# Graph attention, first layer: score product on GpSimd, its sum on ScalarE, end steps of the row tiles further apart

## Chip, cores, metric

One core of a Trainium2 chip. The metric is the device time of one execution in microseconds, the median of the runs shown.

## What is computed

Two graph layers over N = 8192 nodes with D = 256 features and a dense 8192 x 8192 adjacency matrix in which most entries are zero. The change is in the first one, which ends with the score that the second needs of every node (inputs @ H_v):

```python
# layer 0
Wh = (h @ W).reshape(n, H, D)                     # H = 4 heads of 64
e = leaky_relu(e_i[:, None, :] + e_j[None, :, :]) + adj_bias[:, :, None]
e = where(adj_bias == 0, -inf, e)
alpha = softmax(e, axis=1)
x = layernorm(x + elu(einsum('ijh,jhd->ihd', alpha, Wh)))
# layer 1
scores = squeeze(x @ H_v, -1)
logits = where(adj != 0, adj * scores[None, :], neg)
x = layernorm(x + softmax(logits, axis=1) @ x)
```

## The kernel before

All arithmetic is in float32. After a set-up and a projection stage, `fast_layer0` goes over 16 row blocks of 512 rows (SUP). Within a row block it goes over T = 64 chunks of 128 columns. Each engine has its own program, written out by hand, and the engines meet at semaphores only. The first and the last row block are written out apart from the loop over the 14 between them.

For one chunk `c` the engines do this:

- ScalarE and GpSimd write the outer products of heads 0 and 1 (`outer`, L934) and of head 2 (L859) into W, a ring of RING = 4 chunks. Each waits for `mm_done` of the chunk four before, so that its place in the ring is free.
- Once every two chunks (a pair) ScalarE takes |adj| and exp(adj) of a window of the matrix (`exponentiate`, L947, L948), GpSimd masks it (`mask`, L865, L867), and VectorE transposes it into PSUM (`turn`, L765). ScalarE is three pairs ahead and GpSimd two.
- VectorE weighs the chunk (`weigh`): L780 for three heads, L782 for the fourth. Ahead of it it waits for both outer products of the chunk.
- TensorE multiplies (`product`): four matmuls with V (L1014) and four for the denominators (L1016), then raises `mm_done`.

At the beginning of a row block ScalarE copies the sums of the one before out of PSUM, and TensorE waits for that.

A row block's result is finished during the next row block, as four row tiles of 128 rows (IT = 4). The end steps of tile `it` stand behind the work of fixed chunks of each engine's program: a step with start `a` comes behind chunk `a + 11 * it` (STEP = 11, function `when`). One tile's way is:

1. TensorE at chunk 4: `turn_back`, transposes the sums.
2. VectorE at 7: `normalise`, divides by the denominators.
3. GpSimd at 13: `elu_parts`, L875 to L879. It also waits until the buffers of two tiles before are free (`x1_stored`, `s_made`).
4. ScalarE at 15: `elu_exp`, L966.
5. GpSimd at 19: `residual`, L884 and L886, raises `y_made`.
6. VectorE at 17: `stats`, waits for `y_made`, then L809 and L811.
7. GpSimd at 23: `rstd`, L891 to L897.
8. ScalarE at 25: `norm`, L971, raises `x1_made`.
9. VectorE at 24: `score`, L815 (product with hv and its sum in one instruction, which shows as the main one and an accumulator read) and the copy L818 into S; raises `s_made`.
10. SP at 28: `store_x1`, in the queue that also issues the loads of the windows.

The chunk numbers are places in each engine's own program; the engines do not reach the same number at the same time. The tiles of the last row block run behind the loop, where each engine goes through the same steps in turn.

Of the kernel before, what the change touches and what calls it, by code (L numbers as in the profile page):

```python
# [7 lines left out]
ALU = mybir.AluOpType  # L8
ACT = mybir.ActivationFunctionType
AX = mybir.AxisListType  # L10

P = 128
# [501 lines left out]
NS = N // SUP  # L514
# [129 lines left out]
def fast_layer0(nc, sh, F, R, V, x, adj):  # L644
    with ExitStack() as ctx:
# [3 lines left out]
        def sb(name, shape, dt=F32):  # L649
            return ctx.enter_context(nc.sbuf_tensor("l0_" + name, shape, dt))  # L650
# [9 lines left out]
        agg, ex = sb("agg", [P, 2, D]), sb("ex", [P, 2, D])  # L660
        xin = sh.E[:, :, :].rearrange("p (b t) f -> p b (t f)", b=2)
        y = sb("y", [P, 2, D])
        st, s1, eps = sb("st", [P, 6]), sb("s1", [P, 1]), sb("eps", [P, 1])
        gT = [ctx.enter_context(nc.psum_tensor(f"l0_gT{i}", [P, 2, SUP], F32)) for i in range(2)]
        acc = [ctx.enter_context(nc.psum_tensor(f"l0_acc{i}", [P, SUP], F32)) for i in range(2)]
        den = ctx.enter_context(nc.psum_tensor("l0_den", [P, SUP], F32))
# [5 lines left out]
        ab_loaded = [sem(f"ab_loaded{h}") for h in range(H)]  # L672
        ab_used, a_taken, sums_copied, pool_passed = sem("ab_used"), sem("a_taken"), sem("sums_copied"), sem("pool_passed")
        back_made, agg_made, low_made, ex_made = sem("back_made"), sem("agg_made"), sem("low_made"), sem("ex_made")
        y_made, mv_made, rstd_made, x1_made, s_made = sem("y_made"), sem("mv_made"), sem("rstd_made"), sem("x1_made"), sem("s_made")
        xin_loaded = [sem(f"xin_loaded{i}") for i in range(2)]
        x1_stored = [sem(f"x1_stored{i}") for i in range(2)]
        eps_made, sp_passed = sem("eps_made"), sem("sp_passed")
# [82 lines left out]
        def _(dve):  # L761
# [48 lines left out]
                dve.drain()  # L810
                dve.bn_aggr(mv[:, it % 2, 0:2], st[:, :]).then_inc(mv_made, 1)  # L811

            def score(s, it):
                need(dve, x1_made, s * IT + it + 3)
                dve.tensor_tensor_reduce(out=ex[:, it % 2, :], in0=y[:, it % 2, :], in1=sh.hv[:, :], scale=1.0, scalar=0.0,  # L815
                                         op0=ALU.mult, op1=ALU.add, accum_out=s1[:, 0:1])
                dve.drain()
                dve.tensor_copy(sh.S[:, bass.ds(s * IT + it, 1)], s1[:, :]).then_inc(s_made, 1)  # L818

            def body(s, first, last):  # L820
                for c in range(T):
                    g = c // 2 + 1
                    if c == 2 * TOP_AT:
                        take_top(s)
                    if c % 2 == 0 and g < PAIRS:
                        turn(s, g)
                    elif c % 2 == 0 and not last:
                        turn(s + 1, 0)
                    weigh(s, c)
                    if c == 45:  # L830
                        grow(s)
                    if not first:
                        for start, step in ((7, normalise), (17, stats), (24, score)):
                            if when(c, start) is not None:
                                step(s - 1, when(c, start))

# [7 lines left out]
            for it in range(IT + 1):  # L844
                if it < IT:
                    normalise(NS - 1, it)
                if it >= 1:
                    stats(NS - 1, it - 1)
                    score(NS - 1, it - 1)

        @block.gpsimd
        def _(pool):
# [35 lines left out]
            def rstd(s, it):  # L888
# [7 lines left out]
                pool.drain()  # L896
                pool.tensor_scalar(mv[:, b, 3:4], mv[:, b, 3:4], -1.0, 0.0, ALU.mult, ALU.add).then_inc(rstd_made, 1)  # L897

            def body(s, first, last):
                for c in range(T):  # L900
                    outer(s, c)
                    g = c // 2 + AHEAD - 1
                    if c % 2 == 0 and g < PAIRS:
                        mask(s, g)
                    elif c % 2 == 0 and not last:
                        mask(s + 1, g - PAIRS)
                    if not first:
                        for start, step in ((13, elu_parts), (19, residual), (23, rstd)):
                            if when(c, start) is not None:
                                step(s - 1, when(c, start))  # L910

# [8 lines left out]
            for it in range(IT + 1):  # L920
                if it < IT:
                    elu_parts(NS - 1, it)
                if it >= 1:
                    residual(NS - 1, it - 1)
                    rstd(NS - 1, it - 1)

        @block.scalar
        def _(act):
# [39 lines left out]
            def norm(s, it):  # L968
# [2 lines left out]
                act.activation(y[:, b, :], y[:, b, :], ACT.Identity, bias=mv[:, b, 3:4], scale=mv[:, b, 2:3]  # L971
                               ).then_inc(x1_made, 1)

            def body(s, first, last):
                for c in range(T):
                    if c == RING - 1 and not first:
                        copy_sums(s - 1)
                    outer(s, c)
                    g = c // 2 + AHEAD
                    if c % 2 == 1 and g < PAIRS:  # L980
                        exponentiate(s, g)
                    elif c % 2 == 1:
                        if g == PAIRS:
                            raise_max(s)
                        if not last:
                            exponentiate(s + 1, g - PAIRS)
                    if not first:
                        for start, step in ((15, elu_exp), (25, norm)):
                            if when(c, start) is not None:
                                step(s - 1, when(c, start))  # L990

# [8 lines left out]
            for it in range(IT + 1):  # L1000
                if it < IT:
                    elu_exp(NS - 1, it)
                if it >= 1:
                    norm(NS - 1, it - 1)

        @block.tensor
        def _(pe):
# [386 lines left out]
```

## Time and profile before

| | |
|---|---|
| median of 3 runs | 5551.06 us (5549.02 to 5556.61) |
| the profiled execution | 5561.14 us, span 5559.4 us |
| first layer, row blocks | about 170 to 3675 us of the span |
| second layer | from about 3723 us on |
| busy over the span: TensorE, VectorE, ScalarE, GpSimd | 4964.3, 4574.5, 3369.0, 2860.2 us |
| issued transfers | 628.75 MB, mean 113 GB/s |

The shares of the whole span mix two layers. In the second GpSimd has almost nothing to do. For the first layer one reads the windows of a row block, where the busy times of all four engines stand side by side, and the groups by line for what each waits for.

### The profile page before, as it was taken

To read this page: it belongs to the slowest core of one execution; us is meant where nothing else is said; L and a number is where in the kernel's file an instruction comes from. 1 tells how busy PE (TensorE), PEld (TensorE's weight loads), DVE (VectorE), ACT (ScalarE), POOL (GpSimd) and SP (SyncE) were. 2 spreads that over 40 slices of the span, in tenths; PEclk is the share of its full clock that TensorE was granted. 3 is DMA by queue.
4 is the path that set the end of the run, shared out by engine and by line. 5 is a ranking of instruction groups with operands and counts; after the bars stand their busy time and mean duration, and the time that the engine had idled before them with its cause. 6 is when DMAs were issued, how large, how long until landed. Compare 5 with 4: busy or idle time off the path is not lost. (4 is left out here: it accounts for less than half of the span.)

```text
span 5559.4 us, 80739 instructions
## 1 busy us (share of the span) xinstructions
PE 4964.3 (89%) x25172; PEld 2316.8 (42%) x25172; DVE 4574.5 (82%) x4559; ACT 3369.0 (61%) x5056; POOL 2860.2 (51%) x2960
## 2 busy tenths in 40 slices
PE   6798889888888888898888898949999999999998
PEld 4121111111211112121121121218888888888887
DVE  4898899999999989889999899956777777677775
ACT  2676777777767777677676776734444444444443
POOL 0877778778777787787777877830000000000000
PEclk9899999999999999999999999979999999999999
DMA  7654544445444444444444454349888888888883
GB/s 199 116 100 77 95 91 82 89 78 94 89 82 90 89 82 89 90 82 89 82 91 88 82 95 86 65 81 198 167 163 162 159 162 165 160 160 162 164 159 73
DMA packets 616572, 628.75 MB, mean 113 GB/s; under 512 B 27648, under 2 KB 603776, under 8 KB 616064
## 3 DMA queue, kind: packets, MB, share of 16 engines
q1 hardware_dynamic: 616064, 622.60, 59.3%
q8 instruction: 243, 3.98, 0.3%
q14 instruction: 265, 2.17, 0.2%
HBM read 605.55 MB, written 16.92 MB: 112 GB/s over the span
## 5 line engine op out<-in xcount | busy, mean ns | idle before, releaser
L1014 PE MATMUL l_acc<-l_W,V 128*64 128x512 f32 x8192 | 2057.4, 624 | 446.6 <-DVE l_W L782 360.6
L934 ACT ACTIVATE l_W<-l_ab,fac_t 128x512 f32<-128x512 f32 x2048 | 1358.1, 712 | 973.7 <-PE l_den L1016 946.8
L780 DVE SCALAR_TENSOR_TENSOR l_W<-l_W,l_gT 128x1536 f32<-128x1536 f32 x1024 | 1781.4, 1740 | 50.9 <-issue 24.4
L1304 PE MATMUL l_acc<-l_x,l_w 128*128 128x257 f32 x8192 | 1781.6, 380 | 44.1 <-DMA l_x<-x_dram 35.0
L1304 PEld LDWEIGHTS l_acc<-l_x,l_w 128*128 128x128 f32 x8192 | 1557.6, 190 | 268.2 <-issue 35.5
L1270 ACT ACTIVATE l_w<-l_at,neg_bound,sq 128x512 f32<-128x512 f32 x1024 | 777.8, 807 | 993.5 <-PE l_acc L1304 977.3
L1014 PEld LDWEIGHTS l_acc<-l_W,V 128*64 128x64 f32 x8192 | 507.9, 139 | 1916.7 <-DVE l_W L782 977.2
L867 POOL TENSOR_TENSOR adj_ring<-adj_ring,l_shown 128x1024 f32<-128x1024 f32 x512 | 1221.1, 2385 | 79.5 <-issue 8.5
L1016 PE MATMUL l_den<-l_W,fac_z 128*32 128x512 f32 x8192 | 1120.1, 617 | 0.8 <-issue 0.6
L859 POOL TENSOR_SCALAR l_W<-l_ab,fac_t 128x512 f32<-128x512 f32 x1024 | 717.1, 704 | 579.8 <-PE l_den L1016 526.1
L1208 DVE SCALAR_TENSOR_TENSOR l_w<-l_at,l_w 128x1024 f32<-128x1024 f32 x512 | 623.7, 1218 | 456.3 <-ACT l_w L1270 456.3
L1248 POOL TENSOR_TENSOR l_mv<-l_mv,l_eps 128x1 f32<-128x1 f32 x64 | 12.3, 192 | 1662.9 <-DVE l_mv L1225 1662.9
L782 DVE SCALAR_TENSOR_TENSOR l_W<-l_ab,fac_t,l_gT 128x512 f32<-128x512 f32 x1024 | 746.3, 729 | 0.0
L765 DVE STREAM_TRANSPOSE l_gT<-adj_ring 128x1024 f32<-128x1024 f32 x512 | 644.8, 1259 | 59.1 <-POOL adj_ring L867 15.7
L1202 DVE STREAM_TRANSPOSE l_at<-adj_ring 128x1024 f32<-128x1024 f32 x512 | 631.9, 1234 | 49.2 <-issue 26.6
L865 POOL TENSOR_SCALAR l_shown<-l_shown 128x1024 f32<-128x1024 f32 x512 | 534.3, 1044 | 93.9 <-ACT adj_ring L948 52.4
L948 ACT ACTIVATE adj_ring<-adj_ring,fac_nm 128x1024 f32<-128x1024 f32 x512 | 581.0, 1135 | 0.2
L947 ACT ACTIVATE l_shown<-adj_ring 128x1024 f32<-128x1024 f32 x512 | 534.4, 1044 | 32.3 <-PEq L555 22.5
L1016 PEld LDWEIGHTS l_den<-l_W,fac_z 128*32 128x32 f32 x8192 | 163.4, 108 | 875.9 <-issue 875.6
L809 DVE BATCH_NORM_STATS2 l_st<-l_y 128x6 f32<-128x256 f32 x64 | 27.4, 428 | 194.1 <-POOL l_y L886 194.1
L948 ACT ACTIVATION_READ_ACCUMULATOR adj_ring<-adj_ring,fac_nm 128x1 f32 x512 | 96.0, 188 | 0.0
L815 DVE CUSTOM_DVE_ANT_0 l_ex<-l_y,hv 128x256 f32<-128x256 f32 x64 | 86.2, 1347 | 9.3 <-ACT l_y L971 9.3
(116 smaller groups left out, 1134.3 us busy)
## 6 DMA issues: line engine op xcount, KB each, us to landing
adj_ring<-in_adj_dram SPq DMA_DIRECT2D x1024, 512.0 KB, 8.9
f_first<-in_adj_dram SPq DMA_DIRECT2D x32, 512.0 KB, 7.2
l_ab<-a_dram SPq DMA_DIRECT2D x48, 256.0 KB, 4.2
f_x_in<-in_x_dram SPq DMA_DIRECT2D x64, 128.0 KB, 4.2
E<-in_x_dram SPq DMA_DIRECT2D x64, 128.0 KB, 10.0
x_dram<-l_y SPq DMA_DIRECT2D x64, 128.0 KB, 2.1
l_x<-x_dram SPq DMA_DIRECT2D x16, 512.0 KB, 16.2
l_xn<-x_dram SPq DMA_DIRECT2D x16, 512.0 KB, 11.4
```

The costliest lines, as they stand in the source:

```text
L765: dve.transpose(gT[g % 2][:, :, :].rearrange("p h (b i) -> p b h i", b=WB), win[:, g // WP % RING, :, g % WP * 64:(g % WP + 1) * 64].rearr ...
L780: dve.scalar_tensor_tensor(out=w, in0=w, scalar=1.0, in1=g.unsqueeze(1).to_broadcast([P, HD, SUP]), op0=ALU.max, op1=ALU.mult)
L782: dve.scalar_tensor_tensor(out=W[:, c % RING, HD, :], in0=ab[:, HD, :], scalar=F.t[:, c, HD:H], in1=g, op0=ALU.max, op1=ALU.mult).then_inc ...
L859: last = pool.tensor_scalar(W[:, c % RING, h, :], ab[:, h, :], F.t[:, c, h:h + 1], 0.0, ALU.mult, ALU.add)
L867: pool.tensor_tensor(out=part, in0=part, in1=shown[:, g % 2, :, :], op=ALU.mult).then_inc(g_made, 1)
L934: last = act.activation(W[:, c % RING, h, :], ab[:, h, :], ACT.Copy, scale=F.t[:, c, h:h + 1])
L948: act.activation(part, part, ACT.Exp, bias=nm[:, 0:1], scale=1.0, accum_out=F.sums[:, g:g + 1]).then_inc(exp_made, 1)
L1014: pe.matmul(acc[h // 2][half, :], V[:, c, h, :], W[:, c % RING, h, :], start=(c == 0), stop=(c == T - 1))
L1016: last = pe.matmul(den[h * 32:(h + 1) * 32, :], F.z[:, c, h:h + 1].to_broadcast([P, 32]), W[:, c % RING, h, :], start=(c == 0), stop=(c == ...
L1202: dve.transpose(at[:, g % RING, :].rearrange("p (h b i) -> p b h i", h=2, b=WB), win[:, k % RING, :, g % WP * 64:(g % WP + 1) * 64].rearra ...
L1270: last = act.activation(w[:, g % RING, h * SUP:(h + 1) * SUP], at[:, g % RING, h * SUP:(h + 1) * SUP], ACT.Exp, bias=sh.neg_bound[:, 0:1], ...
L1304: mm = pe.matmul(acc[b][it][:, 0:D + 1], w[:, g % RING, h * SUP + it * P:h * SUP + (it + 1) * P], X1[:, c, :], start=(c == 0), stop=(c == ...
```

## The change

The tiles' steps get other places. `residual` goes from chunk 19 to 17 on GpSimd, `stats` from 17 to 19 on VectorE, `rstd` from 23 to 25 on GpSimd, `norm` from 25 to 26 on ScalarE. The score on VectorE is gone. In its place GpSimd multiplies y by hv at chunk 28 (`score_parts`), and ScalarE sums the product over the columns with an activation that accumulates and copies the sum into S at chunk 30 (`score`). The waits follow: GpSimd's product waits for `x1_made`, ScalarE's sum for the new `parts_made`. Behind the loop the two new steps stand behind `rstd` and `norm`.

```diff
-        st, s1, eps = sb("st", [P, 6]), sb("s1", [P, 1]), sb("eps", [P, 1])
+        st, s1, eps = sb("st", [P, 6]), sb("s1", [P, 2]), sb("eps", [P, 1])
...
-            def score(s, it):
-                need(dve, x1_made, s * IT + it + 3)
-                dve.tensor_tensor_reduce(out=ex[:, it % 2, :], in0=y[:, it % 2, :], in1=sh.hv[:, :], scale=1.0, scalar=0.0,
-                                         op0=ALU.mult, op1=ALU.add, accum_out=s1[:, 0:1])
-                dve.drain()
-                dve.tensor_copy(sh.S[:, bass.ds(s * IT + it, 1)], s1[:, :]).then_inc(s_made, 1)
-
...
-                        for start, step in ((7, normalise), (17, stats), (24, score)):
+                        for start, step in ((7, normalise), (19, stats)):
...
-                    score(NS - 1, it - 1)
...
+            def score_parts(s, it):
+                b = it % 2
+                gate(pool, x1_made, s * IT + it + 3, pool_passed)
+                pool.tensor_tensor(out=ex[:, b, :], in0=y[:, b, :], in1=sh.hv[:, :], op=ALU.mult).then_inc(parts_made, 1)
+
...
-                        for start, step in ((13, elu_parts), (19, residual), (23, rstd)):
+                        for start, step in ((13, elu_parts), (17, residual), (25, rstd), (28, score_parts)):
...
+                    score_parts(NS - 1, it - 1)
...
+            def score(s, it):
+                e, b = s * IT + it, it % 2
+                need(act, parts_made, e + 1)
+                act.activation(ex[:, b, :], ex[:, b, :], ACT.Copy, accum_out=s1[:, b:b + 1])
+                act.drain()
+                act.activation(sh.S[:, bass.ds(e, 1)], s1[:, b:b + 1], ACT.Copy).then_inc(s_made, 1)
...
-                        for start, step in ((15, elu_exp), (25, norm)):
+                        for start, step in ((15, elu_exp), (26, norm), (30, score)):
...
+                    score(NS - 1, it - 1)
```

The order shows where the steps stand in a row. On VectorE, around chunks 17 to 19 of a row block in the loop, there stood before (L765 is a transpose, L780 and L782 weigh a chunk, L809 and L811 are the statistics of one tile, L799 and L801 normalise the next):

```order
L809 BN_STATS l_st<-l_y 128x6
L811 BN_AGGR l_mv<-l_st 128x2
L532 REGISTER_ALU
L765 STREAM_TRANSPOSE l_gT<-adj_ring 128x16x2x32
L532 REGISTER_ALU
L780 SCALAR_TENSOR_TENSOR l_W<-l_W,l_gT 128x1536
L782 SCALAR_TENSOR_TENSOR l_W<-l_ab,fac_t,l_gT 128x512
L532 REGISTER_ALU
L799 RECIPROCAL l_r<-l_back 128x4
L801 TENSOR_TENSOR l_agg<-l_back,l_r 128x256
```

At the same place there stands now:

```order
L799 RECIPROCAL l_r<-l_back 128x4
L801 TENSOR_TENSOR l_agg<-l_back,l_r 128x256
L532 REGISTER_ALU
L780 SCALAR_TENSOR_TENSOR l_W<-l_W,l_gT 128x1536
L782 SCALAR_TENSOR_TENSOR l_W<-l_ab,fac_t,l_gT 128x512
L809 BN_STATS l_st<-l_y 128x6
L811 BN_AGGR l_mv<-l_st 128x2
```

The statistics of a tile have moved behind `normalise` of the next tile and one more chunk.

On GpSimd, the second tile's `residual` (L884, L886) stood before behind the mask (L865, L867) of chunk 30, and the outer product (L859) of chunk 31 followed it:

```order
L865 TENSOR_SCALAR l_shown<-l_shown 128x1024
L867 TENSOR_TENSOR adj_ring<-adj_ring,l_shown 128x16x64
L884 TENSOR_SCALAR l_ex<-l_ex 128x256
L886 TENSOR_TENSOR l_y<-l_y,l_ex 128x256
L539 REGISTER_ALU
L859 TENSOR_SCALAR l_W<-l_ab,fac_t 128x512
```

Now it stands behind the mask of chunk 28, where its lines are L876 and L878 (the mask is L857 and L859, the outer product L851 in the changed kernel), with the first tile's product L894 behind it:

```order
L857 TENSOR_SCALAR l_shown<-l_shown 128x1024
L859 TENSOR_TENSOR adj_ring<-adj_ring,l_shown 128x16x64
L876 TENSOR_SCALAR l_ex<-l_ex 128x256
L878 TENSOR_TENSOR l_y<-l_y,l_ex 128x256
L894 TENSOR_TENSOR l_ex<-l_y,hv 128x256
L539 REGISTER_ALU
L851 TENSOR_SCALAR l_W<-l_ab,fac_t 128x512
```

The residual has moved two chunks forward, and three instructions instead of two stand between this mask and the outer product of chunk 29.

## Rows read from the trace of the kernel before

**Rows 1.** Windows, two stretches: us; busy by engine (instructions); TensorE's granted clock; DMA.

```profile
170.25:366.83 196.58, 186.55 (x1024) 41.33 (x1024) 189.09 (x165) 154.68 (x234) 154.14 (x130) 0.98 0.62 112
366.83:3458.22 3091.39, 2708.93 (x14496) 605.33 (x14496) 2803.06 (x2689) 2201.23 (x3346) 2370.63 (x2353) 0.96 0.46 87
```

**Rows 2.** Timeline of VectorE (DVE): start us, us, engine, line, operation, tiles.

```profile
1501.86 1.26 DVE L765 STREAM_TRANSPOSE l_gT<-adj_ring 128x1024 f32<-128x1024 f32 x1
...
1504.68 0.72 DVE L782 SCALAR_TENSOR_TENSOR l_W<-l_ab,fac_t,l_gT 128x512 f32<-128x512 f32 x1
1505.33 1.74 DVE L780 SCALAR_TENSOR_TENSOR l_W<-l_W,l_gT 128x1536 f32<-128x1536 f32 x1
1506.99 0.73 DVE L782 SCALAR_TENSOR_TENSOR l_W<-l_ab,fac_t,l_gT 128x512 f32<-128x512 f32 x1
1507.83 1.26 DVE L765 STREAM_TRANSPOSE l_gT<-adj_ring 128x1024 f32<-128x1024 f32 x1
```

**Rows 3.** Timeline of TensorE (PE) in the same stretch.

```profile
1503.99 1.07 PE L1016 MATMUL l_den<-l_W,fac_z 128*32 128x512 f32 x8
1504.98 1.94 PE L1014 MATMUL l_acc<-l_W,V 128*64 128x512 f32 x8
...
1507.85 0.65 PE L1014 MATMUL l_acc<-l_W,V 128*64 128x512 f32 x2
```

**Rows 4.** Groups by line, 366.83 to 3676 us: busy, mean ns | idle before, releasers.

```profile
L780 DVE SCALAR_TENSOR_TENSOR l_W<-l_W,l_gT 128x1536 f32<-128x1536 f32 x960 | 1670.2, 1740 | 50.1 <-issue 23.5 <-ACT l_W L934 21.8 <-POOL l_W L859 2.0
L934 ACT ACTIVATE l_W<-l_ab,fac_t 128x512 f32<-128x512 f32 x1914 | 1269.7, 712 | 937.7 <-PE l_den L1016 912.2 <-DMA l_ab<-a_dram 25.1
...
L859 POOL TENSOR_SCALAR l_W<-l_ab,fac_t 128x512 f32<-128x512 f32 x959 | 672.0, 705 | 550.2 <-PE l_den L1016 501.9 <-DMA l_ab<-a_dram 47.5
...
L948 ACT ACTIVATION_READ_ACCUMULATOR adj_ring<-adj_ring,fac_nm 128x1 f32 x476 | 89.3, 188 | 0.0
L815 DVE CUSTOM_DVE_ANT_0 l_ex<-l_y,hv 128x256 f32<-128x256 f32 x60 | 84.1, 1401 | 0.0
...
L886 POOL TENSOR_TENSOR l_y<-l_y,l_ex 128x256 f32<-128x256 f32 x60 | 44.1, 734 | 13.0 <-issue 6.2
...
L809 DVE BATCH_NORM_STATS2 l_st<-l_y 128x6 f32<-128x256 f32 x60 | 25.7, 428 | 180.5 <-POOL l_y L886 180.5
L884 POOL TENSOR_SCALAR l_ex<-l_ex 128x256 f32<-128x256 f32 x60 | 24.5, 409 | 5.2
L966 ACT ACTIVATE l_ex<-l_ex 128x256 f32<-128x256 f32 x60 | 24.1, 402 | 0.0
```

**Rows 5.** Timeline of VectorE at one score.

```profile
1589.52 2.10 DVE L815 CUSTOM_DVE_ANT_0 l_ex<-l_y,hv 128x256 f32<-128x256 f32 x1
...
1591.96 1.26 DVE L765 STREAM_TRANSPOSE l_gT<-adj_ring 128x1024 f32<-128x1024 f32 x1
```

**Rows 6.** Timeline of GpSimd (POOL): outer products, elu parts, rstd.

```profile
1505.29 0.69 POOL L859 TENSOR_SCALAR l_W<-l_ab,fac_t 128x512 f32<-128x512 f32 x1 [0.70 <-PE l_den L1016]
...
1509.61 0.71 POOL L859 TENSOR_SCALAR l_W<-l_ab,fac_t 128x512 f32<-128x512 f32 x1
...
1547.81 0.19 POOL L875 COPY fac_r<-l_r 128x4 f32 x1
...
1549.70 1.37 POOL L859 TENSOR_SCALAR l_W<-l_ab,fac_t 128x512 f32<-128x512 f32 x2
...
1618.43 0.71 POOL L859 TENSOR_SCALAR l_W<-l_ab,fac_t 128x512 f32<-128x512 f32 x1
...
1620.69 0.70 POOL L859 TENSOR_SCALAR l_W<-l_ab,fac_t 128x512 f32<-128x512 f32 x1
```

**Rows 7.** Timeline of TensorE at the beginning of a row block.

```profile
1698.25 3.68 PE L1014 MATMUL l_acc<-l_W,V 128*64 128x512 f32 x8 [6.89 <-DVE l_W L782]
```

**Rows 8.** Timeline behind the loop: GpSimd's last residual, ScalarE's norm (ACT).

```profile
3703.67 0.41 POOL L884 TENSOR_SCALAR l_ex<-l_ex 128x256 f32<-128x256 f32 x1
3703.74 0.60 ACT L971 ACTIVATE l_y<-l_y,l_mv 128x256 f32<-128x256 f32 x1 [3.38 <-POOL l_mv L897]
```

More of the change, by code:

```diff
@@ L674, in fast_layer0 @@
         back_made, agg_made, low_made, ex_made = sem("back_made"), sem("agg_made"), sem("low_made"), sem("ex_made")
-        y_made, mv_made, rstd_made, x1_made, s_made = sem("y_made"), sem("mv_made"), sem("rstd_made"), sem("x1_made"), sem("s_made")
+        y_made, mv_made, rstd_made, x1_made, parts_made, s_made = sem("y_made"), sem("mv_made"), sem("rstd_made"), sem("x1_made"), sem("parts_made"), sem("s_made")
         xin_loaded = [sem(f"xin_loaded{i}") for i in range(2)]
```

## Prediction

> **What bounds the kernel now.** Read the row blocks first [rows 1]. In the first layer the one row block without end steps of row tiles lasts 196.58 us; the next 14, each with the end steps of four row tiles, last 3091.39 / 14 = 220.81 us. So the end steps cost 24.2 us a row block, 6.06 us a tile, though few of them are long. The busy times of the same rows say where: VectorE is busy 2803 of 3091 us, TensorE's pipelined matmuls 2709, GpSimd 2371, ScalarE 2201.
>
> Next, the undisturbed order of VectorE [rows 2]: a pair of chunks (one transpose, two pairs of weighing instructions) goes from 1501.86 to 1507.83, that is 5.97 us a pair, without a gap. TensorE needs 2.87 us a chunk, 5.74 us a pair [rows 3]: its next product begins at 1507.85, 0.13 us after VectorE's last instruction of the chunk before ended (1506.99 + 0.73). The two others stand still for TensorE: of the waits in the groups by line, ScalarE's outer products (L934) wait 912.2 us for it and GpSimd's (L859) 501.9 us, because W has a ring of four chunks [rows 4]. So VectorE sets the pace, TensorE is 4% behind it as the next bound, and what VectorE spends between weighing instructions is paid in full.
>
> VectorE spends it in two places. Ahead of the statistics (L809) it stands 180.5 us in 60 tiles for GpSimd's y (L886), 3.01 us a tile [rows 4]. And the score (L815) takes 1.40 us a time in the mean [rows 4]. In the timeline one of 2.10 us starts at 1589.52 and the next instruction at 1591.96, so the step occupies VectorE for its main instruction plus 0.34 us [rows 5]; 0.19 us of that is hidden where a transpose follows, because the step from L782 to a transpose is 0.84 us against 0.65 us to the next L780 [rows 2]. That is every other tile, so the mean is 1.40 + 0.34 - 0.09 = 1.65 us a tile. Of the 6.06 us a tile, 3.01 + 1.65 are these two, and 1.4 us is left for the statistics themselves and for normalise, which stay.
>
> **The change, part by part.**
>
> *Statistics two chunks later, residual two chunks earlier.* VectorE reaches chunk 17 about 3 us before GpSimd has done the residual of its chunk 19. Afterwards the residual stands at GpSimd's chunk 17 and the statistics at VectorE's chunk 19: four chunks more, 4 x 2.98 = 11.9 us, against 3.01 us missing. The residual also needs ScalarE's exp; GpSimd's idle time ahead of L884 is 5.2 us in 60 tiles [rows 4], no more than drains, so the exp is not what is late. I take the whole wait as gone: 180.5 us. What is late next is GpSimd's share of W, below.
>
> *Score off VectorE.* 60 x 1.65 = 99 us of VectorE's time inside the row blocks. On GpSimd the product is one instruction of 128x256 with two inputs; L886 is just that, 0.734 us [rows 4], so 0.75 us a tile. On ScalarE the sum is an ACTIVATE of 128x256 like L966, 0.402 us, an accumulator read like that of L948, 0.188 us, and a copy of one column, for which the same 0.19 us is the nearest row: 0.8 to 1.0 us a tile with the drain. ScalarE waits 912 us for TensorE in these 60 tiles, 15 us a tile, so this is hidden as long as the product comes in time.
>
> A rule speaks against this move. Two-input work of 128x256 costs GpSimd 0.734 us by L886, and VectorE's L815 took 1.401 us in the mean [rows 4]. The Trainium skill, "GPSIMD Engine Reference", section 4.1 Engine selection, would leave an elementwise product on VectorE, GpSimd being about two times slower at two inputs; by it the product would cost more where it goes than where it was, and the 60 tiles would lose instead of saving 99 us. This trace does not agree in the mean, though it may for the shortest L815. As the sum here goes by which engine is waited for, I keep the 99 us; where GpSimd is the one waited for is a rival below.
>
> *GpSimd's new load.* Its pair of chunks: outer product, mask and next outer product start at 1505.29 and 1509.61, 4.32 us, plus 0.68 us for the second outer product, so 5.00 us against VectorE's 5.97 [rows 6]. Per tile it has the elu parts, 1547.81 to 1549.70, 1.89 us; rstd, 1618.43 to 1620.69 less 0.68 us of outer product, 1.58 us [rows 6]; the residual, 0.41 + 0.73 us [rows 4] with its drain about 1.4 us; and now 0.75 us. A tile's 11 chunks are 5.5 x 5.00 + 5.62 = 33.1 us on GpSimd, and 5.5 x 5.97 + 1.4 = 34.2 us on VectorE. It fits with 3% to spare, so what counts is where the steps bunch. At chunks 24 and 25 the elu parts of one tile meet rstd of the tile before, at 28 the residual of the one meets the product of the other. Let 0 be where VectorE starts the transpose for chunks 20 and 21. VectorE ends chunk 20 at 3.54 [rows 2], TensorE is done with it at 3.54 + 0.13 + 2.95 = 6.6 (2.87 us, and 0.08 us by which a chunk's last product overlaps the next), and GpSimd begins outer product 24 at 6.8 (its row at 1505.29 starts 0.23 us after TensorE's 1503.99 + 1.07) [rows 3, 6]. Then 25 at 6.8 + 4.32 + 1.89 = 13.0, 26 at 13.0 + 0.68 + 1.58 = 15.3, 28 at 20.3, and 29 at 20.3 + 4.32 + 1.4 + 0.75 = 26.8, done at 27.5. VectorE wants it at 4 x 5.97 + 3.47 = 27.35. So it is about 0.15 us late, and 0.3 us more if TensorE is not quite caught up by then; around chunks 35 to 41 the same reckoning leaves a microsecond. Two such places a row block (28 and 50): I take 0.7 us a row block, 15 row blocks, **10 us given back**. Bounds: 0, and 2.15 us for each of 60 tiles (product and moved residual both uncovered), 129 us.
>
> *The other moves.* rstd at 25 instead of 23 keeps its six chunks behind the statistics. norm at ScalarE's chunk 26 then waits some 1.3 us for rstd of GpSimd's chunk 25; behind it stands outer product 27, which has over 2 us to spare, and behind x1 stand the store at SP's chunk 28 and, behind that, window loads that wait for VectorE's chunk 30: nothing. The elu parts need the score of two tiles before: score at ScalarE's chunk 30, needed at GpSimd's chunk 35, nothing.
>
> *Row block's start.* TensorE stands 6.89 us for the copies of the sums and then runs slowly, 3.68 us where 1.94 is usual [rows 3, 7]. It stays. With 64 x 2.87 + 6.9 + about 2 us, plus four turn-backs of half a microsecond, TensorE needs 195 us a row block; VectorE will need 220.8 - 4 x 4.66 = 202.2 us. The row block without end steps says the same from the other side: 196.6 + 4 x 1.4 = 202.2 us. TensorE does not become the bound.
>
> *The last row block's tiles* run after the loop with nothing beside them. There the product of the third tile must wait for norm, which ends at 3703.74 + 0.60 = 3704.34, and stands ahead of the last residual, which begins at 3703.67 now [rows 8]: 0.7 + 0.75 us later. The last score is then 0.73 + 0.40 + 0.19 + 0.19 us instead of about 0.7 us. Together **2 us lost** (0 to 5).
>
> Sum: 180.5 + 99 - 10 - 2 = 267 us. The profiled execution took 5561.1 us (span 5559.4), 10 us above the median of the runs, 5551.06. Its 267 us off the median give **5284 us**. A difference under 0.2% (11 us) can't be told from no change.
>
> **The rivals.**
>
> *GpSimd becomes the bound* between chunks 13 and 63: its reserve of 3% is eaten by waits and each tile pays 2.15 us. Against: it now waits 502 us for TensorE [rows 4]. For: that wait is there partly because VectorE stalls, and the stalls go. 180.5 + 99 - 129 - 2 = 148 us, 5403 us. 8%. By the rule of the Trainium skill cited above ("GPSIMD Engine Reference", section 4.1) this is the likely outcome.
>
> *The wait at the statistics stays*, since y comes late for another reason than its place (exp, or the ring). Against: four chunks of distance, and 5.2 us of idle time ahead of L884. Only the score is gained: 99 - 12, 5464 us. 4%.
>
> *Slower: ScalarE stands at the head of its queue.* The score at ScalarE's chunk 30 waits for GpSimd's product, and outer product 31 stands behind it. With 0 at the transpose for chunks 26 and 27, the product ends at about 8.9, ScalarE reaches the score at 8.2, and outer product 31 is needed at 15.4; with 0.9 us of score and 1.3 us of outer product the product may come as late as 13.2. From there each microsecond is paid; 4.66 us a tile is what the change brings, so it turns at 17.9, when GpSimd runs 9 us, three chunks, behind the ring. At 10 us behind it costs 60 x 5.7 = 342 us against 280: about 5613 us. Nothing in the rows shows GpSimd so far behind. 4%.
>
> **How the numbers follow.** Forecast 84%, the rivals 8, 4 and 4%. The forecast's own range goes from no GpSimd stall and a few microseconds more off the row starts, 5551 - 289 = 5262, to half of the bound for the stalls, 5551 - 206 = 5345; I give 8 in 10 to it. All but the last rival are faster by over 0.2%, and I keep 2% for a cancelling: faster 0.94, same 0.02, slower 0.04.
>
> **What would show it.** Idle time ahead of L809 near zero; no L815; row blocks 1 to 14 at 202 to 204 us; VectorE's idle time ahead of L780 for GpSimd's outer product up from 2.0 us in 60 tiles [rows 4] to about 10; TensorE's wait for VectorE shorter. I am wrong if the idle time ahead of L780 takes over what L809 had, or if ScalarE's score waits several microseconds a tile.

## The result

The changed kernel takes **5341.0 us** in the median (5339.43 to 5346.99, four runs), the kernel before in the same comparison 5551.65 us: ratio **0.9622, 95% interval 0.9605 to 0.9638**. That is 211 us gained. Forecast were 267 us and 5284 us, with a range of 5262 to 5345. So 56 us are missing, and the time lies just inside the upper end of the range. The profiled execution of the changed kernel took 5340.84 us, span 5339.1 us; that of the kernel before was 10 us above its median.

The windows of the first layer's row block 0 and of row blocks 1 to 14, and of the second layer from its first to its last matmul (us; busy by engine PE, PEld, DVE, ACT, POOL; granted clock; DMA), in the changed kernel:

```profile
163.17:360.17 197.00, 187.31 (x1024) 41.38 (x1024) 189.09 (x165) 155.07 (x234) 153.31 (x129) 0.98 0.61 112
360.17:3210.99 2850.82, 2650.89 (x14504) 598.24 (x14504) 2718.76 (x2521) 2230.75 (x3514) 2396.11 (x2410) 0.98 0.50 94
3485.30:5316.90 1831.60, 1794.06 (x8192) 1565.07 (x8192) 1271.31 (x1313) 801.40 (x1076) 125.27 (x240) 0.99 0.83 156
```

The same window of the second layer in the kernel before:

```profile
3746.70:5537.40 1790.70, 1781.62 (x8192) 1557.56 (x8192) 1269.46 (x1313) 801.51 (x1076) 126.91 (x240) 1.00 0.86 160
```

Row blocks 1 to 14 went from 220.81 us [rows 1] to 2850.82 / 14 = 203.63 us, inside the 202 to 204 us of the forecast. The second layer, whose code the change does not touch, became 1831.6 - 1790.7 = **40.9 us longer**. The two parts, 12 us that the first layer gave less than the sum (below) and these 40.9 us, are 53 of the 56 us that are missing.

The groups by line of row blocks 1 to 15, which answer to [rows 4] (busy, mean ns | idle before, releasers):

```profile
L780 DVE SCALAR_TENSOR_TENSOR l_W<-l_W,l_gT 128x1536 f32<-128x1536 f32 x960 | 1670.0, 1740 | 47.4 <-issue 29.1 <-ACT l_W L932 17.3
L932 ACT ACTIVATE l_W<-l_ab,fac_t 128x512 f32<-128x512 f32 x1914 | 1267.4, 711 | 613.2 <-PE l_den L1022 557.5 <-issue 54.7 <-DMA l_ab<-a_dram 1.0
L851 POOL TENSOR_SCALAR l_W<-l_ab,fac_t 128x512 f32<-128x512 f32 x959 | 661.6, 695 | 282.1 <-PE l_den L1022 213.8 <-DMA l_ab<-a_dram 65.3
L894 POOL TENSOR_TENSOR l_ex<-l_y,hv 128x256 f32<-128x256 f32 x61 | 44.6, 731 | 0.7 <-ACT l_y L969 0.7
L809 DVE BATCH_NORM_STATS2 l_st<-l_y 128x6 f32<-128x256 f32 x61 | 25.5, 417 | 3.6 <-POOL l_y L878 3.6
```

The 180.5 us ahead of the statistics L809 [rows 4] are down to 3.6 us, and those lie in the one tile behind the loop. ScalarE's and GpSimd's waits for TensorE fell from 912.2 and 501.9 us to 557.5 and 213.8 us.

**Where the second layer lost it.** TensorE's timeline at the end of a pass of the second layer's loop (two row blocks to a pass), in the changed kernel:

```profile
3929.76 12.09 PE L1310 MATMUL l_acc<-l_x,l_w 128*128 128x257 f32 x55
3947.63 225.36 PE L1310 MATMUL l_acc<-l_x,l_w 128*128 128x257 f32 x1024 [5.78 <-issue]
4179.10 21.24 PE L1310 MATMUL l_acc<-l_x,l_w 128*128 128x257 f32 x89 [6.11 <-issue]
```

and in the kernel before, over more than one whole pass:

```profile
4149.67 300.49 PE L1304 MATMUL l_acc<-l_x,l_w 128*128 128x257 f32 x1385
```

Before, the matmuls run through the loop's end without a gap. Now they stand still some 6 us at each of five loop ends, and start again at a lower granted clock (windows of TensorE: us, busy, granted clock, DMA share, GB/s):

```profile
3900.00:3941.00 41.00, 41.00 (x190) 1.00 0.88 165
3947.63:3952.00 4.37, 4.37 (x10) 0.50 0.02 5
3952.00:3958.00 6.00, 6.00 (x25) 0.85 0.00 0
3958.00:3965.00 7.00, 7.00 (x34) 1.00 0.56 116
```

Behind the stall the clock is at 0.50, the 1.2 GHz level, for 4.37 us, then 0.85 in the mean for 6 us: 2.2 + 0.9 us more. With 5.8 us of stall this is 8.9 us a pass; five passes are 44 us by this one pass, against 40.9 us measured.

The stall is TensorE's branch back to the head of the loop. The sequencer's records put its length at 9.1 to 9.8 us now and at 3.3 to 3.4 us before. Two things stand near it in time. In the kernel before VectorE stalls behind its own branch, 8 us ahead of TensorE's:

```profile
4192.90 1.23 DVE L1208 SCALAR_TENSOR_TENSOR l_w<-l_at,l_w 128x1024 f32<-128x1024 f32 x1 [1.09 <-ACT l_w L1270]
4199.41 1.25 DVE L1202 STREAM_TRANSPOSE l_at<-adj_ring 128x1024 f32<-128x1024 f32 x1 [5.28 <-issue]
4200.58 1.18 DVE L1208 SCALAR_TENSOR_TENSOR l_w<-l_at,l_w 128x1024 f32<-128x1024 f32 x1
```

In the changed kernel it does not:

```profile
3929.62 1.23 DVE L1214 SCALAR_TENSOR_TENSOR l_w<-l_at,l_w 128x1024 f32<-128x1024 f32 x1 [1.09 <-ACT l_w L1276]
3930.76 1.24 DVE L1208 STREAM_TRANSPOSE l_at<-adj_ring 128x1024 f32<-128x1024 f32 x1
```

SP's window load waits for that transpose. SP's issues, before (TensorE's branch begins at 4201.18) and now (3937.90):

```profile
4203.16 1.91 SPq L548 DMA_DIRECT2D adj_ring<-in_adj_dram  x4
```

```profile
3935.65 1.91 SPq L548 DMA_DIRECT2D adj_ring<-in_adj_dram  x4
```

So the load was issued about 2 us behind TensorE's branch and is now issued 2.3 us ahead of it. Why does VectorE no longer stall? Its second-layer loop is the same 297 instructions, but the score's removal took 53 instructions out of VectorE's program ahead of it. The page of the profile counts the instruction fetches on queue 14, VectorE's among them, before and now (packets, MB, share):

```profile
q14 instruction: 265, 2.17, 0.2%
```

```profile
q14 instruction: 240, 1.97, 0.2%
```

By the packet times of the traces, a pass of the second layer's loop had five fetches on this queue before (three in the last pass), and has none now.

### The profile page after: what moved, and what is told of

It reads as the page before. It is cut to its first block and busy times, and to the rows that moved or that the text cites. A ratio compares the mean times of both kernels' runs of the same rounds, so it can differ in the third digit from the quotient of the medians.

```text
span 5339.1 us, 80859 instructions
## 1 busy us (share of the span) xinstructions
PE 4910.6 (92%) x25172; PEld 2314.2 (43%) x25172; DVE 4482.7 (84%) x4367; ACT 3403.9 (64%) x5248; POOL 2887.8 (54%) x3024
## 5 line engine op out<-in xcount | busy, mean ns | idle before, releaser
L1020 PE MATMUL l_acc<-l_W,V 128*64 128x512 f32 x8192 | 2011.3, 612 | 245.4 <-DVE l_W L782 162.3
L780 DVE SCALAR_TENSOR_TENSOR l_W<-l_W,l_gT 128x1536 f32<-128x1536 f32 x1024 | 1781.3, 1740 | 48.4 <-issue 30.0
L859 POOL TENSOR_TENSOR adj_ring<-adj_ring,l_shown 128x1024 f32<-128x1024 f32 x512 | 1221.8, 2386 | 79.5 <-issue 8.4
L1022 PE MATMUL l_den<-l_W,fac_z 128*32 128x512 f32 x8192 | 1107.2, 606 | 8.7 <-issue 8.6
L851 POOL TENSOR_SCALAR l_W<-l_ab,fac_t 128x512 f32<-128x512 f32 x1024 | 706.7, 695 | 313.6 <-PE l_den L1022 238.9
L782 DVE SCALAR_TENSOR_TENSOR l_W<-l_ab,fac_t,l_gT 128x512 f32<-128x512 f32 x1024 | 746.5, 729 | 0.0
L765 DVE STREAM_TRANSPOSE l_gT<-adj_ring 128x1024 f32<-128x1024 f32 x512 | 645.0, 1260 | 74.0 <-POOL adj_ring L859 15.7
L857 POOL TENSOR_SCALAR l_shown<-l_shown 128x1024 f32<-128x1024 f32 x512 | 532.4, 1040 | 85.8 <-ACT adj_ring L946 44.4
L189 PE MATMUL f_ps_w<-wx,f_xt 128*128 128x264 f32 x256 | 69.7, 401 | 10.0 <-ACT E L219 5.4
L1258 POOL TENSOR_TENSOR l_mv<-l_mv 128x1 f32<-128x1 f32 x64 | 70.2, 1097 | 10.6 <-issue 3.8
```

Source lines behind the costliest of these rows:

```text
L765: dve.transpose(gT[g % 2][:, :, :].rearrange("p h (b i) -> p b h i", b=WB), win[:, g // WP % RING, :, g % WP * 64:(g % WP + 1) * 64].rearr ...
L780: dve.scalar_tensor_tensor(out=w, in0=w, scalar=1.0, in1=g.unsqueeze(1).to_broadcast([P, HD, SUP]), op0=ALU.max, op1=ALU.mult)
L782: dve.scalar_tensor_tensor(out=W[:, c % RING, HD, :], in0=ab[:, HD, :], scalar=F.t[:, c, HD:H], in1=g, op0=ALU.max, op1=ALU.mult).then_inc ...
L851: last = pool.tensor_scalar(W[:, c % RING, h, :], ab[:, h, :], F.t[:, c, h:h + 1], 0.0, ALU.mult, ALU.add)
L859: pool.tensor_tensor(out=part, in0=part, in1=shown[:, g % 2, :, :], op=ALU.mult).then_inc(g_made, 1)
L1020: pe.matmul(acc[h // 2][half, :], V[:, c, h, :], W[:, c % RING, h, :], start=(c == 0), stop=(c == T - 1))
```

## The experiments

**Place in the program, and time of the load.** Theory: VectorE's loop now lies so that its branch needs no fetch; VectorE and so the window load come early, and TensorE's own instruction fetch waits behind the load. Rival: something else that the change leaves behind. First the 53 instructions are put back, as drains that do nothing:

```diff
+            for _ in range(53):
+                dve.drain()
             for g in range(2):
                 turn(0, g)
             halves(dve, body)
```

> The changed kernel with 53 drains of VectorE put ahead of its second layer, so that VectorE's second-layer loop stands at the same place in VectorE's program (1323 instructions ahead of it) as in the kernel before; nothing else differs. In the profile of the changed kernel the second layer, whose code was not touched, takes 1831.2 us from its first matmul to its last, and 1790.3 us in the kernel before; its matmuls stall about 5.9 us at each of five loop ends. Theory (place in the program: in the kernel before, VectorE stalls about 5 us behind its own loop branch, so that the next window load starts after TensorE's branch; in the changed kernel VectorE doesn't stall, the load starts 2 us ahead of TensorE's branch and the branch takes 9.5 us instead of 3.3): TensorE's five branches 3.3 us, second layer 1790 us, time 5300 us, first layer as in the changed kernel (row blocks 203.6 us). Rival (something else that the change leaves behind, such as times or data of the first layer): second layer stays at 1831 us and the time at 5341 us.

Measured: 5299.5 us, ratio 0.9535 (0.9511 to 0.9558); second layer 1790.6 us, branches 3.5 to 3.8 us, row blocks 203.60 us. The 41 us are back, with 53 instructions more. Then the reverse, 75 drains in the kernel before, with no part of the change:

Measured: 5593.7 us, ratio 1.0064 (1.0040 to 1.0089); second layer 1832.2 us, branches 9.6 to 9.8 us. TensorE's stall is there too:

```profile
4194.70 11.44 PE L1306 MATMUL l_acc<-l_x,l_w 128*128 128x257 f32 x52
4212.15 18.12 PE L1306 MATMUL l_acc<-l_x,l_w 128*128 128x257 f32 x69 [6.01 <-issue]
```

So the place of VectorE's loop alone does it, in either kernel. Next VectorE is left as it is, and the loads of the second layer are held back:

```diff
-                gate(sp, turned, s * PAIRS + WP * (k - RING + 1), sp_passed)
+                gate(sp, turned, s * PAIRS + WP * (k - RING + 1) + 2, sp_passed)
```

> The changed kernel with the window loads of the second layer held back by two pairs of columns (about 7 us): the wait ahead of each load asks for two more transposes. Theory (TensorE's instruction fetch at the loop end queues behind the 2 MB window load that starts 2.25 us ahead of it): the load now starts about 5 us after TensorE's branch, the branch takes 3.3 us instead of 9.5, the second layer 1790 us, the time 5300 us. Rival (the long branch has nothing to do with the load): five stalls of 5.9 us stay, 1831 us and 5341 us. If the later loads come too late for the transposes, VectorE would wait at window bounds; a load takes some 12 us and is wanted 28 us or more after its issue, so that I expect none of it.

> The kernel before with the window loads of its second layer held back by the same two pairs. In it TensorE's loop branch takes 3.3 us already, since VectorE's stall delays the load past it. Theory (collision with the load): nothing to gain, 5551 us within 10 us, second layer 1790 us. Rival (later loads are better for the second layer by themselves, whatever the branch): a gain of about the same 41 us, 5510 us.

Measured: 5305.87 us with the change (ratio 0.9548, 0.9524 to 0.9573), and no measurable difference in the whole time without it (1.0013, 0.9996 to 1.0029). But the branches took 4.9 to 5.3 us with the change and 4.7 to 5.3 us without it, not 3.3, and the second layer 1797.4 and 1799.1 us, not 1790. So I tried three pairs.

> The changed kernel with the window loads of the second layer held back by three pairs instead of two. With two, TensorE's branches took 4.9 to 5.3 us and the second layer 1797.4 us; with drains, 3.5 to 3.8 us and 1790.6 us. Theory (the branch's fetch meets the beginning of the load with two pairs): branches 3.3 us, second layer 1790 us, time 5299 us. Rival (two pairs are already clear of it and the rest is something else): 5.2 us, 1797 us, 5306 us. If loads become late for the transposes, VectorE waits at window bounds and the time rises above 5306 us.

Measured: 5328.64 us (0.9590, 0.9576 to 0.9603), branches 8.4 us. My expectation failed: later was worse. Set against the issue of the last load ahead of the branch, the arrangements so far fall in line, and one pair should be best:

> The changed kernel with the window loads of the second layer held back by one pair instead of two or three. In the traces so far TensorE's loop branch took 9.5 us where the last load was issued 2.4 us ahead of it, 8.4 us at 5.8 us ahead, 5.2 us at 9.3 us ahead, and 3.3 us at 15.7 us ahead: it seems to end 12 to 14 us after the start of the last issue ahead of it, and to take no less than 3.3 us. Theory (the branch's fetch waits for what was issued ahead of it): one pair more puts the last issue 12.2 us ahead and the next 1.1 us behind, so the branch takes 3.3 to 3.7 us, the second layer 1790 us, the time 5299 us, so that the time falls, rises and rises again over 0, 1, 2 and 3 pairs (5341, 5299, 5306, 5329 us). Rival (the later the better up to some point, and the run with three pairs lost for another reason, such as late windows): between none and two pairs, 5.2 to 9.5 us, 5310 to 5330 us.

Measured: **5297.8 us** (0.9532, 0.9519 to 0.9545), branches 3.4 to 3.8 us, second layer 1790.0 us. SP's row here, with TensorE's branch at 3932.34:

```profile
3933.53 2.39 SPq L548 DMA_DIRECT2D adj_ring<-in_adj_dram  x4
```

Of the five passes of each kernel, in us from the beginning of TensorE's branch (the expectation above puts the issues up to 0.4 us otherwise):

| | last load issued | its packets run | TensorE's fetch begins | branch lasts | second layer |
|---|---|---|---|---|---|
| change | -2.3 | -1.3 to about 10.2 | 6.2 to 6.9 | 9.1 to 9.8 us | 1831.6 us |
| change, 3 pairs later | -5.7 | -4.7 to 6.1 | 5.5 to 5.7 | 8.4 to 8.5 | 1822.7 |
| change, 2 pairs later | -9.1 | -8.1 to 2.7 | 2.1 to 2.6 | 4.9 to 5.3 | 1797.4 |
| change, 1 pair later | -12.6 | -11.6 to about -0.8 | 0.9 to 1.0 | 3.4 to 3.8 | 1790.0 |
| before | -16.1 | -15.1 to about -3.8 | 0.9 to 1.0 | 3.3 to 3.4 | 1790.7 |
| change with 53 drains | -16.1 | -15.1 to about -3.8 | 0.9 to 1.0 | 3.5 to 3.8 | 1790.6 |

The packet times of the traces show what the branch waits for. In each of these branches one instruction fetch of 16384 bytes runs on queue 8, and the branch ends 1.4 to 1.7 us behind its landing. With no load's packets running the fetch begins 0.9 to 1.0 us into the branch. While a load's packets run, it begins 2.1 to 6.9 us into it, with most of the load behind it. The busy tenths of the DMA engines show the two cases. Before, in slices of 1.25 us from 4175 us on, the branch (4201.18 to 4204.50) falls into the quiet between two loads:

```profile
DMA  9999991019999999920000069999999759999999
```

In the changed kernel, in slices of 0.75 us from 3925 us on, nearly the whole branch (3937.90 to 3947.35) lies under one load:

```profile
DMA  9999999999920004999999999999941000000000
```

Loads come every 13.8 us, and the packets of one run for some 11 us of them, so only a small part of a period is free. The kernel with one pair is faster than the kernel before and than the changed one, 43 us less than the changed one.

**The two halves of the change.** First the steps apart alone, with the score on VectorE at chunk 29:

```diff
-                        for start, step in ((7, normalise), (17, stats), (24, score)):
+                        for start, step in ((7, normalise), (19, stats), (29, score)):
...
-                        for start, step in ((13, elu_parts), (19, residual), (23, rstd)):
+                        for start, step in ((13, elu_parts), (17, residual), (25, rstd)):
...
-                        for start, step in ((15, elu_exp), (25, norm)):
+                        for start, step in ((15, elu_exp), (26, norm)):
```

> The kernel before with the steps of a tile further apart (residual at chunk 17 on GpSimd, statistics at 19 on VectorE, root at 25, normalising at 26) and the score left on VectorE as the one instruction that it was, at chunk 29. Theory (the terms of the prediction add): the wait of the statistics goes, 180.5 us over 60 tiles, 12.0 us in each row block: row block 208.8 us (220.8 in the kernel before), time 5551 - 180 = 5371 us; VectorE's program is as long as before, so the second layer takes 1790 us and TensorE's branches 3.3 us. Rival (part of the wait comes back as another one, since VectorE is early elsewhere): row block 211 to 215 us, time 5400 to 5460 us.

Measured: 5370.23 us (0.9664, 0.9649 to 0.9678), row block 208.42 us, second layer 1790.8 us: as expected in the whole. Its groups, row blocks 1 to 14:

```profile
L780 DVE SCALAR_TENSOR_TENSOR l_W<-l_W,l_gT 128x1536 f32<-128x1536 f32 x896 | 1557.9, 1739 | 12.2 <-issue 9.7 <-ACT l_W L934 0.2
L765 DVE STREAM_TRANSPOSE l_gT<-adj_ring 128x1024 f32<-128x1024 f32 x448 | 564.4, 1260 | 107.0 <-issue 70.4
L815 DVE CUSTOM_DVE_ANT_0 l_ex<-l_y,hv 128x256 f32<-128x256 f32 x56 | 54.2, 967 | 0.0
```

The score L815 takes 0.967 us here, against 1.40 us at chunk 24 [rows 4]. So the whole came out right by two differences that cancel: the score became 4 x 0.43 = 1.7 us cheaper in a row block, and VectorE's other idle time rose by 1.6 us (table below). Then the score alone, with the steps at their old places:

> The changed kernel with the old places for the other steps (statistics at 17, residual at 19, root at 23, normalising at 25): only the score is moved to GpSimd and ScalarE. Theory (terms add): 1.65 us less of VectorE for each of 60 tiles and 0.7 us in a row block given back by GpSimd: row block 220.8 - 6.6 + 0.7 = 214.9 us; the second layer, for which VectorE's loop stands where it stands in the changed kernel, 1831 us; time 5551 - 99 + 10 + 41 = 5503 us. Rival (a VectorE that is ahead waits that much longer for the residual at the statistics): row block 220 to 221 us, time 5590 us, and the wait at the statistics up from 3.0 to 4.6 us.

> The kernel with the score moved and the steps left at their old places, without GpSimd's product (ScalarE sums y itself, the scores leave hv out). With the product its row block took 219.3 us where 214.9 was forecast, and the wait at the statistics rose from 3.0 to 3.6 us. Theory A (the product holds up GpSimd, for whose residual VectorE waits in this arrangement, and gives the gain back): row block 214 to 216 us, wait at the statistics back to 3.0 us, time 5490 to 5520 us. Theory B (VectorE without the score only comes earlier to a wait that GpSimd's other work sets): row block 218 to 220 us, wait at 3.5 us or more, time 5555 to 5570 us, second layer 1831 us in both.

Measured: 5568.56 us (1.0017, 1.0008 to 1.0026) with the product, 5533.93 us (0.9951, 0.9936 to 0.9967) without; second layer 1832 us in both. The waits at the statistics, with and without:

```profile
L809 DVE BATCH_NORM_STATS2 l_st<-l_y 128x6 f32<-128x256 f32 x56 | 24.0, 428 | 199.8 <-POOL l_y L878 199.8
```

```profile
L809 DVE BATCH_NORM_STATS2 l_st<-l_y 128x6 f32<-128x256 f32 x56 | 23.9, 428 | 175.8 <-POOL l_y L878 175.8
```

"Terms add" falls here: the score alone gave 1.8 us of a row block, not 5.9. The product accounts for 2.0 us of the missing 4.1: with it the wait is 14.27 us a row block, without it 12.56, against 12.17 before. The run without it came out between my two theories. VectorE's time in row blocks 1 to 14, per row block, from windows and groups:

| | row block | busy | idle ahead of L809 | other idle |
|---|---|---|---|---|
| before | 220.81 us | 200.22 | 12.17 | 8.42 |
| steps apart alone | 208.42 | 198.37 | 0 | 10.05 |
| score moved alone | 218.98 | 194.48 | 14.27 | 10.23 |
| the same, no product | 216.98 | 194.87 | 12.56 | 9.54 |
| the change | 203.63 | 194.20 | 0 | 9.43 |
| change, 53 drains, no product | 204.37 | 194.64 | 0 | 9.73 |
| change, 53 drains, four products | 213.30 | 194.94 | 0 | 18.36 |

The other idle time of the change is 1.0 us above that of the kernel before, and most of this stands ahead of the transposes. Before and now:

```profile
L765 DVE STREAM_TRANSPOSE l_gT<-adj_ring 128x1024 f32<-128x1024 f32 x448 | 564.2, 1259 | 37.9 <-DVE l_W L782 2.0
```

```profile
L765 DVE STREAM_TRANSPOSE l_gT<-adj_ring 128x1024 f32<-128x1024 f32 x448 | 564.4, 1260 | 52.5 <-issue 9.9 <-DVE l_W L782 4.9
```

**What the product and the sum cost.** With the 53 drains in place, the product is left out (the scores then leave hv out, and ScalarE's sum waits for `x1_made` instead), or written four times:

```diff
-                        for start, step in (..., (25, rstd), (28, score_parts)):
+                        for start, step in (..., (25, rstd)):
...
-                act.activation(ex[:, b, :], ex[:, b, :], ACT.Copy, accum_out=s1[:, b:b + 1])
+                act.activation(ex[:, b, :], y[:, b, :], ACT.Copy, accum_out=s1[:, b:b + 1])
```

```diff
+                for _ in range(3):
+                    pool.tensor_tensor(out=ex[:, b, :], in0=y[:, b, :], in1=sh.hv[:, :], op=ALU.mult)
+                    pool.drain()
                 pool.tensor_tensor(out=ex[:, b, :], in0=y[:, b, :], in1=sh.hv[:, :], op=ALU.mult).then_inc(parts_made, 1)
```

> The changed kernel with the 53 drains ahead of the second layer, and without GpSimd's product: ScalarE sums y itself, so the scores that it makes leave hv out. It measures what the product costs where it stands. Forecast was 10 us, 0.7 us in a row block. Theory: row block 202.9 us instead of 203.6, time 5290 us, 10 us under the kernel with drains alone (5299.5 us). Rival (product hidden altogether): no difference, 5299 us. Other rival (GpSimd as a bound, each product in full, 2.15 us x 4): row block 195 us, time 5170 us.

> The changed kernel with the 53 drains, and GpSimd's product written four times over: 3 x 0.84 us more for each tile, 10 us more of GpSimd in a row block. Without any product the row block was no shorter. Theory (GpSimd has slack left with the steps apart: it waits 4.6 us in a row block for chunks of TensorE at its outer product, and takes the work out of that and its other waits): row block 204 to 207 us, time 5300 to 5345 us. Rival (GpSimd is the next bound, its slack used up by the first product): row block 212 to 214 us, time 5420 to 5450 us.

Measured: without the product 5311.0 us (0.9552, 0.9537 to 0.9567), not faster than the 5299.5 us with it; with four, 5444.45 us (0.9784, 0.9766 to 0.9801), row block 213.30 us: the rival came true, and not the theory. Three more products are paid nearly in full: 9.7 of 10 us. The cost shows ahead of the weighing L780, though the profile puts little of it down to GpSimd by name:

```profile
L780 DVE SCALAR_TENSOR_TENSOR l_W<-l_W,l_gT 128x1536 f32<-128x1536 f32 x896 | 1559.0, 1740 | 168.4 <-issue 116.8 <-ACT l_W L935 42.8 <-POOL l_W L851 7.5
```

Most of it is GpSimd's all the same. At chunks 29, 51 and 63 VectorE stands 41.7, 35.6 and 26.7 us in 14 row blocks, and each time L780 begins 0.1 us behind the end of GpSimd's outer product of the same chunk. The one product of the changed kernel does this at chunk 29 alone. In one row block GpSimd makes the product, then two outer products; the first of them, that of chunk 29, ends at 2284.96, and VectorE, which stood 0.40 us, begins at 2285.05:

```profile
2283.55 0.73 POOL L894 TENSOR_TENSOR l_ex<-l_y,hv 128x256 f32<-128x256 f32 x1
2284.26 1.36 POOL L851 TENSOR_SCALAR l_W<-l_ab,fac_t 128x512 f32<-128x512 f32 x2
2285.05 1.75 DVE L780 SCALAR_TENSOR_TENSOR l_W<-l_W,l_gT 128x1536 f32<-128x1536 f32 x1 [0.40 <-issue]
```

So it is in 13 of the 14 row blocks, 5.0 us together; at chunk 51 there is no such wait. Without the product, and with the steps apart alone, the wait at chunk 29 is gone too. Why the row block without the product was no shorter all the same (204.37 against 203.60 us) stays open.

Last, on the kernel with loads one pair later, ScalarE's sum is left out; one column of the product stands for it, so the scores are not right:

```diff
-                act.activation(ex[:, b, :], ex[:, b, :], ACT.Copy, accum_out=s1[:, b:b + 1])
-                act.drain()
-                act.activation(sh.S[:, bass.ds(e, 1)], s1[:, b:b + 1], ACT.Copy).then_inc(s_made, 1)
+                act.activation(sh.S[:, bass.ds(e, 1)], ex[:, b, 0:1], ACT.Copy).then_inc(s_made, 1)
```

> The changed kernel with the second layer's loads one pair later, and with ScalarE's sum left out: it only copies one column of the product into S, so the scores are wrong. Taking the score off VectorE after the steps were moved apart gained 208.4 - 203.6 = 4.8 us in a row block, not the 6.6 us of the prediction; without GpSimd's product nothing of the rest came back. Theory (the rest goes to ScalarE's sum: in 14 row blocks VectorE waits 17.3 us for ScalarE's outer product, 1.2 us in a row block, and 0.2 us in all where the score stayed on VectorE): row block 202.4 us instead of 203.5, time 5281 us instead of 5297.8. Rival (the rest is not on ScalarE; VectorE, with less to do, is simply nearer to the pace that TensorE's ring and GpSimd allow): row block 203.3 to 203.8 us, time 5295 to 5300 us.

Measured: 5299.77 us (0.9541, 0.9525 to 0.9557), row block 203.39 us against 203.27 with the sum. The rival holds: the sum is hidden. The 4.8 us that the score's move gave behind the steps' move fit the score's shorter time there: (0.967 + 0.34 - 0.09) x 4 = 4.9 us.

## Why the prediction was right or wrong

- **The bound** was read rightly: VectorE sets the pace of a row block, and what it no longer waits for or does came off the row block: 17.2 us, forecast 17.9 to 18.6.
- **The wait at the statistics**, 180.5 us: gone inside the loop. VectorE's other idle time rose from 8.42 to 9.43 us a row block, 1.0 us that the sum did not have as such.
- **The score**, 99 us: VectorE's busy time fell by 6.0 us a row block, 90 us in 15, forecast 6.6 with the gaps. The step was right only behind the other one: with the wait still there, the score's move alone gave 1.8 us. The prediction's rival of the wait that stays, which left 99 - 12 us of gain in it, was mis-sized for that reason, as far as the run with the score moved alone stands for it: about 27 us in row blocks 1 to 15 (15 x 1.8).
- **GpSimd's 10 us**: the reckoning had the first place right and the sum too large. It put GpSimd 0.15 us, or up to 0.45 us, late at chunk 29; VectorE waits some 0.4 us there, in 13 of 14 row blocks. At the other place, behind chunk 50, it does not wait. That makes about 5.4 us in 15 row blocks where 10 were taken. The sign that I named, VectorE's wait for GpSimd's outer product up from 2.0 to 10 us, could not show it, since the profile puts this wait under "issue". The rival of GpSimd as the bound, 5403 us, did not occur. The Trainium skill, "GPSIMD Engine Reference", section 4.1 Engine selection, advises against two-input elementwise work on GpSimd, at about half of VectorE's speed. The trace agrees where like stands beside like: the product took 0.731 us on GpSimd, and VectorE's plain product of the same size (L801) 0.425 us. The prediction set against it the 1.40 us of L815, which makes the sum as well. For the time it did not matter, as VectorE is the engine that is waited for.
- **Behind the loop**, 2 us lost: the last row block with its end fell from 252.4 to 237.5 us, 14.9 where another row block fell by 17.2, so 2.3 us lost.
- **The range**: that the time lies inside it is luck. Its upper end was meant for GpSimd's stalls, which measured about 5 us, and what filled it came from a stage that the sum does not have. The upper end is also not the sum of its terms: with half of the bound, 180.5 + 99 - 64.5 - 2 is 213 us and 5338 us, not 206 and 5345, and 5341.0 us lies above that.
- **The step that failed** is the one where the sum was taken from the whole time: "Its 267 us off the median give 5284 us". It takes for granted that all outside the sum stays. The first layer gave 14 x 17.18 + 14.9 = 255 us, 12 us less than the sum; the second layer took 40.9 us back, since 53 instructions fewer on VectorE moved its loop, that moved a load, and the load's packets held up the instruction fetch of TensorE's branch five times. With this undone in two ways the changed kernel takes 5297.8 and 5299.5 us, 14 to 16 us above the forecast.

## What to carry to other kernels

Compare the stages that a change does not touch as well: a stage with the same code can become slower because instructions ahead of it went away. Where a loop's end stalls an engine with "issue" as the only releaser, look at which loads' packets run during the branch, and shift the gate of these loads by a step either way, trying more than one distance. A wait that the profile puts under "issue" can still be one for another engine: compare the end of that engine's work with the start of the waiting one. Take work off an engine only after the wait that follows it is gone, or count the gain as what the wait leaves.

## What the hardware showed that was not expected

- A branch back to the head of TensorE's second-layer loop cost 3.3 to 9.8 us. It ended 1.4 to 1.7 us behind the landing of its instruction fetch, and the fetch began 0.9 to 1.0 us into it with no load's packets running, up to 6.9 us into it under a load. In the longer ones the array runs dry. The first layer's branches took 8 to 10 us in most row blocks too; there VectorE sets the pace.
- VectorE's loop of 297 instructions stalled 5.3 us at its branch with 1323 instructions ahead of it, and not with 1270 (changed) or 1398 (75 drains). The fetches on its queue are of 8192 bytes. The Trainium skill, "Vector Engine (DVE) Microarchitecture Reference", section 1.2, states 64 bytes an instruction, which makes 128 to a fetch; 1398 and 1270 differ by just 128. The Trainium skill, "Runtime: NRT & Kernel Launch", section Instruction fetch mechanics, says that a taken branch whose target is no longer held stalls on a fetch; VectorE's 5.3 us with five fetches a pass in the one place, and neither stall nor fetch in the other, agree.
- One and the same instruction, L815, took 1.40 us in the mean at chunk 24 and 0.967 us at chunk 29. What stands beside it on other engines differs; which of it counts was not tried.
